# An LSTM and its experts as one stage, tanh for every gate, and a rounded feed-forward stage shared by four engines

### What does this kernel compute?

```python
# layers 0 and 3, LSTM
a = xw_t + prev_h @ Wh
i, f, o = sigmoid(a[:, :H]), sigmoid(a[:, H:2 * H]), sigmoid(a[:, 2 * H:3 * H])
g = tanh(a[:, 3 * H:])
next_c = f * prev_c + i * g
next_h = o * tanh(next_c)
# layer 3, feed-forward: 8 experts, the two with the highest shares count
h = silu(x @ gate_w[e] + gate_b[e]) * (x @ up_w[e] + up_b[e])
y += share[e] * (h @ down_w[e] + down_b[e])
# layer 2, feed-forward: weights rounded to -1, 0, 1, activations to 8-bit integers
scale = 127.0 / clip(max(abs(x)), 1e-05)
xq = clip(round(x * scale), -128.0, 127.0) / scale
```

### What does the change do?

Three things. In both LSTM stages the sigmoids are computed as tanh: sigmoid(z) = (1 + tanh(z/2))/2, with the factors put into the weights, the biases and the state, which is carried doubled; one activation makes the three first gates, and the cell state lies in SBUF. In the rounded stage the tiles' input maxima are taken four tiles at a time, ScalarE multiplies, adds the rounding constant and computes silu, GpSimd subtracts the constant and clips, and the sum over partitions is a product with ones. And the last LSTM and the last experts become one stage: the input products of 16 steps go straight into the PSUM banks in which the steps accumulate, time is cut into quarters, and beside the steps 64, 65, ... of a quarter stand 57 pieces of the experts of the quarter before it, one behind each step on every engine; the last quarter's pieces follow the last step. A piece on TensorE is one 512-column product or half a second layer.

```diff
 def lstm_stage(nc, tag, src, dst, wx, wh, bias, h0, ident):
...
                 with act.Fori(0, T // U) as i:
                     for u in range(U):
                         s = i * U + u
                         act.wait_ge(gates_psum, s + 1)
-                        nc.scalar.activation(gates[:, :], acc[:, u % 2, 0:2 * B], ACT.Sigmoid)
-                        nc.scalar.activation(cand_cell[:, 0:B], acc[:, u % 2, 2 * B:3 * B],
-                                             ACT.Tanh).then_inc(gates_ready, 1)
+                        nc.scalar.activation(gates[:, 0:3 * B], acc[:, u % 2, 0:3 * B], ACT.Tanh).then_inc(gates_ready, 1)
                         act.wait_ge(o_psum, s + 1)
-                        nc.scalar.activation(out_gate[:, :], acc_o[:, u % 2, 0:B], ACT.Sigmoid)
+                        nc.scalar.activation(out_gate[:, :], acc_o[:, u % 2, 0:B], ACT.Tanh)
                         act.wait_ge(cell_ready, s + 2)
-                        nc.scalar.activation(tanh_c, cand_cell[:, B:2 * B], ACT.Tanh).then_inc(tanh_ready, 1)
...
+def lstm_expert_stage(nc, tag, x, hs, wx, wh, bias, h0, router, w_gate, b_gate, w_up, b_up, w_down, b_down, rank, ident):
...
+        MOE_STEPS = 57
...
+        def experts_at(n):
+
+            c, q = divmod(n, QUARTER_STEPS)
+            return (c - 1, q) if c >= 1 and q < MOE_STEPS else None
...
+                    nc.tensor.matmul(into, wx_half[:, g * P:(g + 1) * P], x_b[:, :, w * LW:(w + 1) * LW].rearrange("p b t -> p t b"),
+                                     start=False, stop=False, skip_group_check=True)
+
+                def step_products(n):
...
+                    for k in range(3):
+                        pe.wait_ge(s[("h_ready", "rest_ready", "low_ready")[k]], n + 1)
+                        for at, g in enumerate(FIRST):
+                            for part in range(3 - k):
+                                last = nc.tensor.matmul(ifg(n, at, at + 1), w_part[part][:, g * P:(g + 1) * P], h_parts[k],
+                                                        start=False, stop=(k == 2), skip_group_check=True)
+                    last.then_inc(s["gates_psum"], 1)
...
+                    for k in range(3):
+                        for part in range(3 - k):
+                            last = nc.tensor.matmul(o_gate(n), w_part[part][:, OUT_GATE * P:(OUT_GATE + 1) * P], h_parts[k],
+                                                    start=False, stop=(k == 2), skip_group_check=True)
+                    last.then_inc(s["o_psum"], 1)
...
+                def experts(c, q):
...
+                    if q == 11:
+                        pe.wait_ge(s["share_t_ready"], c + 1)
+                        for a in range(TILES):
+                            last = nc.tensor.matmul(out_ps[:, 1, a, :], share_t[:, a * P:(a + 1) * P], b_down, start=True, stop=True)
+                        last.then_inc(s["down_bias_psum"], 1)
+                    e, at = divmod(q - FIRST_BLOCK, BLOCK)
+                    if 0 <= e < NEXP and at < 4:
+                        first_layer(c, e, at // 2, at % 2)
...
+                for n in range(T):
+                    step_products(n)
+                    w, m = divmod(n, LW)
+                    if w + 1 < LWAVES:
+                        for at in range(4):
+                            if m == INPUT_STEPS[at]:
+                                inputs(w + 1, at)
+                    if experts_at(n):
+                        experts(*experts_at(n))
+                for q in range(MOE_STEPS):
+                    experts(NCHUNK - 1, q)
...
+                def experts(c, q):
+                    e, at = divmod(q - FIRST_BLOCK, BLOCK)
+                    if 0 <= e < NEXP and at in (1, 3):
+                        n = at // 2
+                        unit = 2 * (NEXP * c + e) + n
+                        act.wait_ge(s["gate_psum"], unit + 1)
+                        if unit >= 2:
+                            act.wait_ge(s["hid_ready"], unit - 1)
+                        nc.scalar.activation(silu[:, n, :], gate_ps[:, n, :], ACT.Silu, bias=b_gate[:, e, n:n + 1]).then_inc(s["silu_ready"], 1)
...
+                for n in range(T):
+                    w, m = divmod(n, LW)
+                    act.wait_ge(s["gates_psum"], n + 1)
+                    nc.scalar.activation(gates[:, 0:3 * B], ifg(n), ACT.Tanh).then_inc(s["gates_ready"], 1)
+                    act.wait_ge(s["o_psum"], n + 1)
+                    nc.scalar.activation(out_gate[:, :], o_gate(n), ACT.Tanh).then_inc(s["o_ready"], 1)
+                    act.wait_ge(s["cell_ready"], n + 2)
+                    nc.scalar.activation(tanh_c[:, :], state, ACT.Tanh, scale=0.5).then_inc(s["tanh_ready"], 1)
...
+                    if experts_at(n):
+                        experts(*experts_at(n))
+                for q in range(MOE_STEPS):
+                    experts(NCHUNK - 1, q)
...
+                def hidden_layer(c, e, n):
+                    unit = 2 * (NEXP * c + e) + n
...
+                    nc.vector.scalar_tensor_tensor(hidden[:, e % 2, n, :], up_ps[:, n, :], b_up[:, e, n:n + 1], silu[:, n, :], ALU.add,
+                                                   ALU.mult).then_inc(s["hid_ready"], 1)
...
 def bit_ffn_stage(nc, tag, src, x, w, ident, ident_bf):
...
-                pool.wait_ge(s["size_ready"], 1)
-                nc.gpsimd.partition_all_reduce(size_all[:, :], size[:, :], P, RADD).then_inc(s["all_ready"], 1)
...
+                def round_prod(n):
+                    pool.wait_ge(s["pnum_ready"], n + 1)
...
+                    nc.gpsimd.tensor_scalar(pq[:, n % 2, :], pnum[:, n % 2, :], MAGIC, 127.0, ALU.subtract,
+                                            ALU.min).then_inc(s["pq_ready"], 1)
...
-                    if more:
-                        first_half(n + 1, 1 - u)
+                    if n >= 2:
+                        act.wait_ge(s["prod_ready"], n - 1)
+                    nc.scalar.activation(act_gate[:, n % 2, :], gate_ps[:, n % 2, :], ACT.Silu,
+                                         scale=back[:, 0, n:n + 1]).then_inc(s["gate_ready"], 1)
...
+                def scale_prod(n):
+                    act.wait_ge(s["quant_p_ready"], 2 * (n + 1))
+                    if n >= 2:
+                        act.wait_ge(s["pq_ready"], n - 1)
+                    nc.scalar.activation(pnum[:, n % 2, :], prod[:, n % 2, :], ACT.Identity, bias=magic[:, :],
+                                         scale=quant_p[:, n:n + 1]).then_inc(s["pnum_ready"], 1)
...
+                    dve.wait_ge(s["gate_ready"], n + 1)
+                    dve.wait_ge(s["up_psum"], n + 1)
...
+                    nc.vector.scalar_tensor_tensor(prod[:, u, :], up_ps[:, u, :], back[:, 1, n:n + 1], act_gate[:, u, :], ALU.mult,
+                                                   ALU.mult).then_inc(s["prod_ready"], 1)
+                    dve.wait_ge(s["prod_ready"], n + 1)
+                    nc.vector.tensor_reduce(top_p[:, n:n + 1], prod[:, u, :], AX_X, ALU.max,
+                                            apply_absolute_value=True).then_inc(s["top_p_ready"], 1)
+                    dve.wait_ge(s["top_p_ready"], n + 1)
+                    nc.vector.tensor_scalar(top_p[:, n:n + 1], top_p[:, n:n + 1], 1e-5, 1.0 / 127.0, ALU.max,
+                                            ALU.mult).then_inc(s["top_p_scaled"], 1)
+                    dve.wait_ge(s["top_p_scaled"], n + 1)
+                    nc.vector.reciprocal(quant_p[:, n:n + 1], top_p[:, n:n + 1]).then_inc(s["quant_p_ready"], 1)
+                    nc.vector.tensor_scalar(back_p[:, n:n + 1], mean[:, 2:3], top_p[:, n:n + 1], None, ALU.mult).then_inc(s["quant_p_ready"], 1)
+
...
-            lstm_stage(nc, "l3r", x, y, l3["wx"], l3["wh"], l3["b"], cond, ident)
-            expert_stage(nc, "l3f", y, x, l3["f_r"], l3["f_wg"], l3["f_bg"], l3["f_wu"], l3["f_bu"], l3["f_wd"], l3["f_bd"],
-                         rank, ident)
+            lstm_expert_stage(nc, "l3r", x, y, l3["wx"], l3["wh"], l3["b"], cond, l3["f_r"], l3["f_wg"], l3["f_bg"], l3["f_wu"],
+                              l3["f_bu"], l3["f_wd"], l3["f_bd"], rank, ident)
```

More of the change, by code:

```diff
@@ L89, in lstm_stage @@
         o_psum = mem.sem("o_psum")
-        cand_cell, tanh_c = pre[:, 3, 0:2 * B], pre[:, 3, 2 * B:3 * B]
+        cand_cell, state, tanh_c = gates[:, 2 * B:4 * B], gates[:, 3 * B:4 * B], pre[:, 3, 0:B]
         xw_psum, xw_act, xw_dve = mem.sem("xw_psum"), mem.sem("xw_act"), mem.sem("xw_dve")
@@ L149, in _ @@
             def _(act):
+                act.wait_ge(bias_ready, 1)
                 for c in range(NCHUNK):
@@ L1862 @@
 BIT_BLOCKS = BIT_INNER // P
+GROUP = 4
 def bit_ffn_stage(nc, tag, src, x, w, ident, ident_bf):
@@ L1884, in bit_ffn_stage @@
-        out = mem.sb("out", [P, P])
-        y_ps, turned_ps = mem.ps("y_ps", [P, CHUNK]), mem.ps("turned_ps", [P, 2 * CHUNK], BF16)
+        magic = mem.sb("magic", [P, 1])
```

(133 more changed lines are left out.)

465 lines of the change are left out of this document (359 added, 106 removed).

### Where does the old version spend its time?

The page is one execution under the profiler, slowest core; times in us unless marked ns, Lnnn a source line. Parts: engine busy times, 40 slices in busy tenths (PEclk is TensorE's granted clock), DMA queues, the critical chain, the costliest instruction groups (busy, mean ns, idle before and its releaser), DMA issues. The chain is left out here.

```text
span 3340.9 us, 95261 instructions
## 1 busy us (share of the span) xinstructions
PE 2893.4 (87%) x36217; PEld 2207.5 (66%) x36219; DVE 1839.4 (55%) x7113; ACT 1103.1 (33%) x4381; POOL 798.6 (24%) x1701
## 2 busy tenths in 40 slices
PE   5889999973888897789999999998347799999988
PEld 3557888872555665567777777766125488888755
DVE  3544444455444544566667666653657744444677
ACT  1233222220222232344444444443234422222222
POOL 2111111101110000365656555563003211111000
PEclk9996555555998697555555555555559855555799
DMA  1000000000000001353453534442000000000000
GB/s 77 2 2 0 0 0 0 0 0 34 2 2 1 0 0 60 65 106 74 89 94 69 102 75 93 90 80 42 38 0 2 1 0 0 0 0 0 1 0 13
DMA packets 223598, 101.39 MB, mean 30 GB/s; under 512 B 89472, under 2 KB 220544, under 8 KB 222464
## 3 DMA queue, kind: packets, MB, share of 16 engines
q1 hardware_dynamic: 223360, 98.10, 14.4%
HBM read 89.68 MB, written 8.39 MB: 29 GB/s over the span
## 5 line engine op out<-in xcount | busy, mean ns | idle before, releaser
L621 POOL TENSOR_TENSOR l2r_beta_s<-l2r_state,l2r_beta_f 128x256 f32<-128x256 f32 x512 | 365.8, 736 | 392.1 <-ACT l2r_state L528 377.2
L528 ACT ACTIVATE l2r_state<-l2r_pre 128x256 f32<-128x256 f32 x512 | 191.5, 417 | 273.8 <-DVE l2r_pre L776 273.8
L776 DVE TENSOR_TENSOR l2r_pre<-l2r_o_ps,l2r_beta_s 128x256 f32<-128x256 f32 x512 | 193.4, 419 | 82.7 <-PE l2r_o_ps L419 77.0
L419 PE MATMUL l2r_o_ps<-l2r_rows,l2r_outer 32*128 32x128 f32 x2048 | 207.6, 493 | 16.4 <-DVE l2r_rows L768 16.4
L407 PE MATMUL l2r_d_ps<-l2r_state,l2r_kq 128*32 128x128 f32 x2056 | 175.9, 421 | 13.3 <-ACT l2r_state L528 12.8
L419 PEld LDWEIGHTS l2r_o_ps<-l2r_rows,l2r_outer 32*128 32x128 f32 x2048 | 139.2, 307 | 41.0 <-issue 30.0
L134 PE MATMUL l3r_acc<-l3r_xw,main_base 128*128 x512 | 154.6, 389 | 1.6 <-issue 1.6
L134 PE MATMUL l0r_acc<-l0r_xw,main_base 128*128 x512 | 154.3, 388 | 1.6 <-issue 1.6
L768 DVE TENSOR_TENSOR l2r_rows<-l2r_d_ps,main_even_layers 128x128 f32<-128x128 f32 x257 | 74.9, 291 | 141.8 <-PE l2r_d_ps L407 140.3
L221 POOL COPY main_y<-l3r_h_ring 128x8 f32 x256 | 50.7, 198 | 423.1 <-DVE l3r_h_ring L202 423.1
L221 POOL COPY main_y<-l0r_h_ring 128x8 f32 x256 | 50.7, 198 | 422.3 <-DVE l0r_h_ring L202 422.3
(11 more groups left out here) (562 smaller groups left out, 7773.4 us busy)
## 6 DMA issues: line engine op xcount, KB each, us to landing
l2r_beta_f<-l2r_beta_store SPq DMA_DIRECT2D x256, 256.0 KB, 7.3
main_odd_layers<-in_l SPq DMA_DIRECT2D x1, 4826.5 KB, 14.0
main_odd_layers<-in_l SPq DMA_DIRECT2D x1, 3672.0 KB, 16.0
l2r_v_store<-l2r_v_part SPq DMA_DIRECT2D x32, 96.0 KB, 3.4
l2r_v_rows<-l2r_v_store SPq DMA_DIRECT2D x16, 192.0 KB, 3.3
main_decay<-in_decay SPq DMA_DIRECT2D x1, 3072.0 KB, 10.5
main_even_layers<-in_l SPq DMA_DIRECT2D x1, 2762.5 KB, 9.1
l2r_beta_store<-l2r_beta_tok SPq DMA_DIRECT2D x64, 32.0 KB, 2.0
```

The source lines that it names most:

```text
L419: last = nc.tensor.matmul(o_ps[:, c, 0:P], outer[chunk_rows(c), n // TC % 2, n % TC, :, :].rearrange("p a b -> p (a b)"), rows[chunk_rows( ...
L528: nc.scalar.activation(state[:, h * 2 * P:(h + 1) * 2 * P], pre[:, h * 2 * P:(h + 1) * 2 * P], ACT.Tanh).then_inc(state_ready[h], 1)
L621: nc.gpsimd.tensor_tensor(beta_s[:, half].rearrange("p (c i) -> p c i", i=N2), state[:, half].rearrange("p (c i) -> p c i", i=N2), beta_f[ ...
L776: nc.vector.tensor_tensor(pre[:, half].rearrange("p (c n) -> p c n", c=2), o_ps[:, 2 * h:2 * h + 2, 0:P], beta_s[:, half].rearrange("p (c ...
```

### How long did it take before?

| what | us |
|---|---|
| median of the runs | 3344.09 |
| the profiled execution, its time | 3342.73 |
| the profiled execution, its span | 3340.9 |
| TensorE busy | 2893.4 (87%) |
| VectorE busy | 1839.4 (55%) |
| ScalarE busy | 1103.1 (33%) |
| GpSimd busy | 798.6 (24%) |

### What was expected?

The prediction took the LSTM stages as serial chains of 256 steps whose engines wait for each other, and the rounded stage as bound by VectorE's serial work. 3344 - 132 - 62 = 3150 us, range 3085 to 3245.

### Did it help?

Run time went down by 4.8%.

The kernel after takes 3185.6 us (median of 4 runs, 3182.33 to 3195.8), beside 3345.8 us for the kernel before (median of 4 runs): a ratio of 0.952, 95% interval 0.949 to 0.955. The profiled execution has a span of 3180.5 us, 160.4 us less than 3340.9.

The account below looks back on a forecast made before the run.

Parts of the forecast that it names:

- Shorter steps without pieces: Last LSTM stage: the 85 steps without experts take 1.75 us each, 149 us, from 1.80 us a step.
- the identity product: LSTM step: the fp32 product of 0.59 us between the gates' products and the output gate's goes.
- The clock that goes to and fro: Merged last stage: 517 us at full clock, 654 at the lower; a mixture nearer the upper gives 560, 132 saved.
- The rounded stage: Rounded stage: 7.4 us a tile falls to a 3.8 us chain shared among four engines; 62 us saved with the all-reduce.
- The first LSTM stage: First LSTM stage: loses its second gate activation, output gate still late, result scaled at the end; no change.
- The sum: Whole kernel: 3344 us less 132 (merged stage) and 62 (rounded stage) gives 3150 us.

### Why was the prediction right, and where it missed?

**The main cause.** The kernel is 160 us shorter, and 112.5 us of it are the merged stage. Three of the four quarters of the experts, 209.1 x 3/4 = 157 us that stood behind the steps, now run beside them and cost 58 us there (the 255 intervals between steps take 512.3 us; at 1.78 us each they would take 454). That saves 99 us. It is shown by a kernel that differs in this alone: with the same pieces left behind the last step the span was 3277.0 us, 96.5 us more than 3180.5. The set-up fell from 19.8 to 8.6 us, 11 more. The rest, some 3 us, is the shorter step (454 us for 255 in place of 686.5 - 19.8 - 209.1 = 457.6), less a last quarter that takes 53.1 us where a quarter took 52.3. With this stage alone changed the kernel takes 3230.9 us, a ratio of 0.966.

**Shorter steps without pieces: mostly missed.** The prediction took 1.75 us for such a step, because the identity product between the gates' products and the output gate's goes and one activation replaces two; measured is 1.78, from 1.79 between two states before. The identity product was not what the step waited for. Without it the output gate starts 0.16 us behind the first gates in place of 0.60, but the new state comes 0.87 us behind them, 0.89 before: the path through the cell is as long. The single activation saves 0.06 us on it, and tanh, which now reads and writes SBUF, loses 0.05. A step before and one after:

```profile
2909.12 0.18 ACT L164 ACTIVATE l3r_gates<-l3r_acc 128x16 f32<-128x16 f32 x1 [0.93 <-PE l3r_acc L127]
...
2909.82 0.16 ACT L170 ACTIVATE l3r_pre<-l3r_pre 128x8 f32<-128x8 f32 x1
2910.01 0.16 DVE L202 TENSOR_TENSOR l3r_h_ring<-l3r_out_gate,l3r_pre 128x8 f32<-128x8 f32 x1 [0.23 <-ACT l3r_pre L170]
```

```profile
2718.41 0.19 ACT L1874 ACTIVATE l3r_gates<-l3r_bank 128x24 f32<-128x24 f32 x1 [0.94 <-PE l3r_bank L1755]
...
2719.04 0.21 ACT L1878 ACTIVATE l3r_tanh_c<-l3r_gates 128x8 f32<-128x8 f32 x1 [0.29 <-DVE l3r_gates L2019]
2719.28 0.17 DVE L2024 SCALAR_TENSOR_TENSOR l3r_h_ring<-l3r_out_gate,l3r_tanh_c 128x8 f32<-128x8 f32 x1 [0.27 <-ACT l3r_tanh_c L1878]
```

**The clock that goes to and fro: right, its share a choice.** Forecast were 517 us for the stage at the full clock, 654 at the lower, and 560 for a mixture whose share was chosen and not derived; it took 574. The mixture comes to (560 - 8 - 149 - 52)/171 = 2.05 us for a step with a piece, and 2.12 was measured. In the steps the granted clock is 0.50 while only small products run, is 1.00 from 35 to 39 us after a quarter's first piece until shortly behind its last, and does so in each quarter. By the Trainium skill, "TensorE: Matmul & The Clock Gate", Part 1, the slow clock is the default and "activity releases the throttle"; the trace agrees in kind: the clock stays low while TensorE does the steps' small products alone, rises when wide products have stood beside them for a while, and falls when they end. Forecast for the full clock was 1.8 us a step; measured 1.94: twelve steps in sixteen took 1.80, and the four that also carry an input product, which the forecast left out, 2.36. At the lower clock 2.6 us was forecast, set by TensorE; the steps with a wide product alone took 2.53, those with an input product besides 3.27 to 3.39.

**What the low clock costs.** Of the 57 pieces of a quarter, counted from 0, one stands behind each step. The first 16 steps with pieces of the three quarters take 40 us more than steps without pieces, of the 58. With products that nobody reads put into TensorE's gaps, so that the clock came up, the steps of pieces 9 to 11 took 1.99, 2.39 and 2.72 us at a clock of 1.00, and 3.59, 3.38 and 4.63 at 0.50; those of pieces 4 to 6 took 2.73, 1.80 and 2.36 in place of 3.27, 2.53 and 3.39. That is 4.5 and 2.3 us a quarter, about 7 of 13. The fillers are not what made them short: in two kernels with an unchanged merged stage the clock came up by itself at pieces 5 and 6 of the first quarter that has pieces, and their steps took 1.91 and 2.39 us. The step beside the exponential is another matter: 3.1 us at either clock, with a table load of 1.28 us in front of its gates. In no run was the clock held through a whole opening. Put together from the steps that had it in one run or another, 16 steps at the high clock would take some 34 us (an estimate) in place of 41.5 to 42.8, and 28.5 without pieces; what of the 6 us between 28.5 and 34 is due to table loads, routing or input products stays open.

**The rounded stage: mis-sized.** The prediction took a tile to be set by "the chain from gate through product and scaling back to the next gate" at 3.8 us, and so 62 us saved; it was 51.9, as a tile takes 4.47 us, from 7.4 before. What was missing is the order of the queues, which puts the output of the tile before (scaling on ScalarE, transpose, sum on VectorE) between a gate and the next product: the gate was done at 2402.46 and the product began at 2403.34, 0.88 us later, behind that sum. GpSimd's rounding, the slowest operation of a tile with 1.92 us, hardly matters: on VectorE it takes 0.43 us, and with it there a tile still took 4.39 us. That the queue order sets the pace is read from the rows and fits this run; it was not tested by changing the order.

**The first LSTM stage: missed by some 4 us.** The prediction was "no change", as the output gate still comes late and the result is scaled at the end. The stage took 480.1 to 482.8 us in the six kernels that have the new form (482.8 in the kernel after) and 477.1 and 478.0 in the two that have the old one. That the output gate comes late held: ScalarE takes it 0.60 us after the first gates in both kernels (734.36 to 734.96 before, 738.76 to 739.36 after). But the tanh behind it now reads its state from SBUF; between its start and the new state's lie 0.21 us in place of 0.19. From the first to the last new state the steps take 460.0 us (458.9 to 460.0 in the six), 457.4 before (458.2 in the other), and 1.6 us lie in the scaling of the whole result at the end. Before, then after:

```profile
735.06 0.16 ACT L170 ACTIVATE l0r_pre<-l0r_pre 128x8 f32<-128x8 f32 x1
735.25 0.16 DVE L202 TENSOR_TENSOR l0r_h_ring<-l0r_out_gate,l0r_pre 128x8 f32<-128x8 f32 x1 [0.23 <-ACT l0r_pre L170]
```

```profile
739.45 0.18 ACT L164 ACTIVATE l0r_pre<-l0r_gates 128x8 f32<-128x8 f32 x1
739.66 0.16 DVE L197 SCALAR_TENSOR_TENSOR l0r_h_ring<-l0r_out_gate,l0r_pre 128x8 f32<-128x8 f32 x1 [0.30 <-ACT l0r_pre L164]
...
740.24 1.23 DVE L201 TENSOR_SCALAR main_y<-main_y 128x2048 f32<-128x2048 f32 x1
```

**The sum.** 3344 - 132 - 62 = 3150 us was forecast, 3185.6 measured. 20 us less came from the merged stage, 10 less from the rounded one, and the part ahead of the rounded stage was 5 us longer. Of the 20, 14 are the stage itself (574 for 560) and 5.5 the start of the sum: 692 us was added up from stretches that begin 4 us ahead of the stage and overlap by 1, while the two stages took 686.5.

### What carries over to other kernels?

A serial chain of small operations on three engines leaves room for independent wide work, if that is cut into pieces of about the chain's gap and each piece's inputs come a step earlier on the other engines: 157 us of experts cost 58 beside the steps. Price such a piece at both clocks, as the first ones of each quarter ran at the low one here. Count what only some steps carry, as the input products here. In the first quarter an early high clock was lost beside the pieces that give TensorE nothing (1 and 2 in one kernel, 8 in three), so do not let such pieces stand together without need. And before giving an operation to another engine, follow the loop through the order of every queue: the rounded stage kept its pace (4.39 us a tile for 4.47) when its slowest operation became four times faster.

### What did the runs show of the hardware?

- GpSimd took 1.92 us for a one-input `tensor_scalar` with two operations over 128x512 from fp32 to bf16, VectorE 0.43 us for the same when it was moved there. The Trainium skill, "GPSIMD Engine Reference", section 4.1, calls one-input work on GpSimd "roughly line-rate"; for this operation the measurement decides, and it is 4.5 times VectorE's. A plain cast of 128x512 from fp32 to bf16 took GpSimd 0.61 us in the merged stage's set-up, so it is not so for all one-input work.
- A tanh over 128x8 took 0.16 us from PSUM to PSUM, 0.18 from SBUF to PSUM and 0.21 from SBUF to SBUF. That PSUM is the quicker destination for ScalarE is also in the Trainium skill, "ScalarE: Activation LUTs", section "Step-by-step: what each stage is for"; the trace agrees (0.18 for 0.21), and shows it for the source too (0.16 for 0.18).
- A granted clock that was gained could be lost within a few steps: with wide products added ahead of a quarter's first piece it stood at 1.00 to 2732, and from 2736 at 0.50, although steps went on, beside pieces 0 to 2 that have hardly any work for TensorE.
- The same merged stage did not always get the same clock: in two kernels it came up for 7 us at pieces 5 and 6 of the first quarter, in the kernel after it did not, and the steps took 509.2 us for 512.3.
- The time of stages that no edit touched moved by some microseconds between runs: the first new state of the merged stage came at 2610.5, 2610.2, 2608.2 and 2606.4 in four kernels that are equal up to there. A difference in time of that size between two kernels says nothing by itself; it has to be found inside the stage.
